# Folding the floor sums onto x by TensorE and ScalarE instead of VectorE, with another split of the high planes, five product buffers and written-out chunks

**Trace summary.** The page is one execution under the profiler, slowest core; times in us unless marked ns, Lnnn a source line. Parts: engine busy times, 40 slices in busy tenths (PEclk is TensorE's granted clock), DMA queues, the critical chain, the costliest instruction groups (busy, mean ns, idle before and its releaser), DMA issues.

```text
span 1430.6 us, 10474 instructions
## 1 busy us (share of the span) xinstructions
PE 611.9 (43%) x2654; PEld 321.1 (22%) x2654; DVE 1218.6 (85%) x1439; ACT 762.4 (53%) x553; POOL 450.9 (32%) x475
## 2 busy tenths in 40 slices
PE   0765159100025656565307741590000265555564
PEld 0332024000013333333203320240000133333332
DVE  5888099999879999999548880999998799989995
ACT  0441066222159998988304410662222599979984
POOL 2554032000035544545005530320000445434550
PEclk9998569655559999999758975796555689989998
DMA  7049800101133333332380498001011333373344
GB/s 277 0 49 116 100 0 0 67 0 67 67 126 106 91 95 102 95 99 77 78 198 0 53 112 99 1 0 67 0 67 67 127 104 98 89 207 89 108 119 125
DMA packets 17590, 119.62 MB, mean 84 GB/s; under 512 B 4896, under 2 KB 5152, under 8 KB 14752
## 3 DMA queue, kind: packets, MB, share of 16 engines
q1 hardware_dynamic: 7488, 67.32, 22.2%
q0 software_dynamic: 10080, 52.08, 12.7%
HBM read 61.97 MB, written 28.70 MB: 63 GB/s over the span
## 4 chain that ended last, share of the span: by engine, by line
DVE 56%; DMA 15%; issue 11%; PE 11%; SPq 3%; ACT 2%; POOL 2%; DVEq 1%; ACTq 0%; POOLq 0%
DVE work L950 23%; DVE work L360 12%; PE banks L1123 7%; DMA act_a<-shared 7%; DMA work<-factors,where 6%; PE banks L1186 3%; DVE work L1043 3%; DVE act_a L1055 3%; DVE shared L937 3%; SPq L442 2%; DVE work L1047 2%; DVE shared L902 2%; DVE act_a L831 1%; DVE work L1046 1%; DVE work L831 1%
## 5 line engine op out<-in xcount | busy, mean ns | idle before, releaser
L564 POOL DMA_INDIRECT work<-factors,where x126 | 259.7, 2061 | 593.2 <-DVE where L1031 349.1
L360 DVE SCALAR_TENSOR_TENSOR work<-work,weight,shared 128x2016 f32<-128x2016 f32 (+2 forms) x252 | 400.6, 1620 | 28.2 <-POOL work L577 21.3
L727 ACT ACTIVATE work<-work 128x2016 int16<-128x2016 f32 x168 | 315.0, 1876 | 87.0 <-DVE work L360 87.0
L950 DVE CUSTOM_DVE_ANT_1 work<-shared 128x4418 uint8<-128x4418 f32 (+2 forms) x68 | 323.2, 4812 | 0.1
L1186 PE MATMUL banks<-work,by_half 128*128 128x336 f16 x1008 | 188.1, 327 | 284.0 <-DVE work L1043 161.1
L731 ACT ACTIVATE work<-work 128x2016 f16<-128x2016 int8 x112 | 211.1, 1885 | 3.5
L1186 PE MATMUL banks<-work,by 128*128 128x336 f16 x1008 | 183.0, 321 | 0.0
L1186 PEld LDWEIGHTS banks<-work,by_half 128*128 128x128 f16 x1008 | 91.1, 103 | 376.4 <-DVE work L1043 195.6
L701 ACT ACTIVATE work<-shared 128x4704 int8<-128x4704 f32 x8 | 33.0, 4124 | 226.2 <-DVE stat L950 226.2
L783 DVE BATCH_NORM_STATS2 work<-shared x256 | 100.1, 460 | 30.3 <-DMA shared<-act_a 25.4
L1169 PE MATMUL banks<-stat,halfsum 128*128 128x90 f32 x4 | 1.5, 470 | 270.3 <-DVE stat L971 270.3
(11 more groups left out here) (150 smaller groups left out, 866.8 us busy)
## 6 DMA issues: line engine op xcount, KB each, us to landing
factors<-shared SPq DMA_DIRECT2D x8, 2352.0 KB, 7.0
act_a<-shared SPq DMA_DIRECT2D x32, 576.0 KB, 34.0
shared<-in_x_dram SPq DMA_DIRECT2D x2, 4608.0 KB, 18.5
shared<-act_a SPq DMA_DIRECT2D x16, 576.0 KB, 10.8
out_dram<-act_a SPq DMA_DIRECT2D x6, 1008.0 KB, 11.4
work<-factors,where POOLq DMA_INDIRECT x126, 5.0
out_dram<-act_a SPq DMA_DIRECT2D x2, 912.0 KB, 16.4
out_dram<-act_a SPq DMA_DIRECT2D x2, 336.0 KB, 4.0
```

The costliest lines, as they stand in the source:

```text
L360: eng.scalar_tensor_tensor(out=pt[:, m % NBUF, k0:k1 + 1, :], in0=wins, scalar=weight[:, j:j + 1], in1=f, op0=ALU.mult, op1=ALU.mult).then ...
L564: pool.indirect_dma_start(nb[:, n % NSLOT, at:at + size], None, kept[L].rearrange("p (e o) -> (p e) o", o=1), IndirectOffsetOnAxis(where[: ...
L727: act.activation(first.bitcast(I16), pt[:, m % NBUF].rearrange("p k e -> p (k e)"), ACT.Copy, bias=-0.5, scale=2.0).then_inc(s_q, 1)
L950: dve.tensor_tensor_reduce(out=spare[:, n % 2, 0:rows, 0:width], in0=fa[:, ca, ra:ra + rows, wa:wa + width], in1=fa[:, cb, rb:rb + rows, w ...
```

**Old kernel.**

| | us |
|---|---|
| median of 3 runs | 1431.85 (1430.13 to 1432.06) |
| profiled execution, its own time | 1432.43 |
| span of the profiled execution | 1430.6 |
| VectorE (DVE) busy | 1218.6 (85%) |
| ScalarE (ACT) busy | 762.4 (53%) |
| TensorE (PE) busy | 611.9 (43%) |
| GpSimd (POOL) busy | 450.9 (32%) |
| VectorE idle ahead of products (L360), of this put down to the gather | 28.2, 21.3 |
| mean granted TensorE clock | 0.79 of full |

**Reference program.**

```
def _conv_ref(x, ..., kernel_w, kernel_b):                      # L0, L2
    kern = einsum('bchw,fc->bfhw', x, kernel_w) + kernel_b      # f = 64 * 7
    return einsum('bchw,bokhw->bohw', x, kern.reshape(B, 64, 7, H, W))

def _motif_ref(feature):                                        # L1, L3; G = 16, K = 3, Cg = 4
    slices = [feature[:, :, ki:ki + Hm, kj:kj + Wm] for ki in range(K) for kj in range(K)]
    motif = stack(slices, axis=2).reshape(B, G, 9, Cg, L)
    ...                                                         # nearest neighbour u_max, count c_max
    motif_nn = take_along_axis(motif, u_max, axis=3)
    term = floor(motif * motif_nn * c_max / Cg)
    out_ser = motif * batch_mask + term
    ...
    for k in range(9):
        out[..., ki:ki + Hm, kj:kj + Wm] += ser2[:, :, :, k]    # fold
    return out

x = x + _conv_ref(_gn(x), ...);  x = x + _motif_ref(_gn(x))
x = x + _conv_ref(_gn(x), ...);  x = x + _motif_ref(_gn(x))
```

**Change tried.** TensorE gets per channel four half-precision matmuls that add a constant (two matrices of -4624 and -5780 against a plane of ones) and two fp32 matmuls of the identity with the rows of x. ScalarE then copies both banks over x (`summed`), in its own order ahead of the rounding of a later item. `onto_x` goes from VectorE. ScalarE makes the high plane of every odd item, six of twelve, and VectorE makes the other six. There are five product buffers, numbered through the chunks, and the loops over chunks on TensorE, ScalarE and VectorE are written out.

```diff
--- before.py
+++ after.py
@@ -40,7 +40,7 @@
 GR = CH + K - 1
 GT = GR * W + 4
 NSLOT = 3
-NBUF = 4
+NBUF = 5
 ITEMS = CG * K
 OUT_AFTER = (2, 5)
 LAG = 2
@@ -65,6 +65,8 @@
 BY = 1024.0
 ONE = 0x6400
 OFFSET = KK * (BY / 2 + (BY + HIGH) * 128)
+LESS = (4624.0, 5780.0)
+assert P * sum(LESS) == OFFSET
 
 
 def elem(i):
@@ -154,7 +156,7 @@
 STRIPS = 4
 WORK = 13120
 
-HIGH_ACT = [m for m in range(ITEMS) if m % K != K - 1]
+HIGH_ACT = [m for m in range(ITEMS) if m % 2]
 HIGH_VEC = [m for m in range(ITEMS) if m not in HIGH_ACT]
 LAST_C = [elem(CG * j + CG - 1)[0] for j in range(NJ)]
 NTILE = NCH * NJ
@@ -267,6 +269,8 @@
         later_image = sb("later_image", [P, 1])
         by_half = sb("by_half", [P, P], F16)
         by_128 = sb("by_128", [P, P], F16)
+        less = sb("less", [P, len(LESS), P], F16)
+        ones = sb("ones", [P, HB], F16)
         cover = sb("cover", [P, 5, 3])
         all_nine = sb("all_nine", [P, P])
 
@@ -357,12 +361,12 @@
             tile = nb[:, j % NSLOT, (K - 1 - ki) * W + K - 1 - k1:(K - 1 - ki) * W + K - 1 - k1 + CW]
             wins = bass.AP(tile.tensor, tile.offset, [tile.ap[0], (1, cnt), tile.ap[-1]])
             f = shared[:, bass.ds(t * CW + (m // K) * FA, CW)].unsqueeze(1).to_broadcast([P, cnt, CW])
-            eng.scalar_tensor_tensor(out=pt[:, m % NBUF, k0:k1 + 1, :], in0=wins, scalar=weight[:, j:j + 1], in1=f,
+            eng.scalar_tensor_tensor(out=pt[:, (t * ITEMS + m) % NBUF, k0:k1 + 1, :], in0=wins, scalar=weight[:, j:j + 1], in1=f,
                                      op0=ALU.mult, op1=ALU.mult).then_inc(s_p, 1)
 
-        def halves_of(m):
-
-            return [pt[:, m % NBUF].rearrange("p k e -> p (k e)")[:, n * K * CW // 2:(n + 1) * K * CW // 2]
+        def halves_of(t, m):
+
+            return [pt[:, (t * ITEMS + m) % NBUF].rearrange("p k e -> p (k e)")[:, n * K * CW // 2:(n + 1) * K * CW // 2]
                     for n in range(2)]
 
         def conv_group(pair, g):
@@ -467,6 +471,9 @@
             pool.memset(chanavg[:, :], 0.0)
             pool.memset(togroup[:, :, :], 0.0)
             pool.memset(eps[:, :], EPS)
+            pool.memset(ones[:, :], 1.0)
+            for n, value in enumerate(LESS):
+                pool.memset(less[:, n, :], -value)
 
 
             for half in range(HALVES):
@@ -720,19 +727,30 @@
                 inside(TERMS - 1)
                 for c in range(1, CG):
                     sign(c)
-                def chunk(t):
+                def summed(t, c):
+
+                    act.wait_ge(s_pe, t * ITEMS + (ITEMS * NCH * L + CRED_PE + K * (c + 1)))
+                    rows = act_a[:, bass.ds(t * CW + c * FA, CW)].rearrange("p (h e) -> p h e", h=2)
+                    act.activation(rows, banks[:, 2 * c:2 * c + 2, 0:HB], ACT.Copy).then_inc(s_xadd, 1)
+
+                def chunk(t, first_chunk):
                     for m in range(ITEMS):
-                        first, second = halves_of(m)
+                        c, rest = divmod(m - LAG - 4, K)
+                        if rest == 0 and (c >= 0 or not first_chunk):
+                            summed(t if c >= 0 else t - 1, c % CG)
+                        first, second = halves_of(t, m)
                         products_done(act, t, L, LAST_OF_M[m])
-                        act.activation(first.bitcast(I16), pt[:, m % NBUF].rearrange("p k e -> p (k e)"), ACT.Copy,
+                        act.activation(first.bitcast(I16), pt[:, (t * ITEMS + m) % NBUF].rearrange("p k e -> p (k e)"), ACT.Copy,
                                        bias=-0.5, scale=2.0).then_inc(s_q, 1)
                         if m in HIGH_ACT:
                             act.wait_ge(s_q, t * ITEMS + (ITEMS * NCH * L + m + 1))
                             act.activation(second.bitcast(F16), first.bitcast(I8)[:, 1::2], ACT.Copy,
                                            bias=BY + HIGH).then_inc(s_high, 1)
 
-                with act.Fori(0, NCH) as t:
-                    chunk(t)
+                for t in range(NCH):
+                    chunk(t, t == 0)
+                summed(NCH - 1, CG - 2)
+                summed(NCH - 1, CG - 1)
 
         @block.vector
         def _(dve):
@@ -1037,7 +1055,7 @@
 
                 def floors(t, m):
 
-                    first, second = (part.bitcast(U16) for part in halves_of(m))
+                    first, second = (part.bitcast(U16) for part in halves_of(t, m))
                     if m in HIGH_ACT:
                         dve.wait_ge(s_high, t * len(HIGH_ACT) + (len(HIGH_ACT) * NCH * L + HIGH_ACT.index(m) + 1))
                         dve.tensor_scalar(first, first, LOW, ONE, ALU.bitwise_and, ALU.bitwise_or).then_inc(s_fl, 1)
@@ -1047,22 +1065,10 @@
                         dve.tensor_scalar(first, first, 8, ONE | HIGH, ALU.logical_shift_right, ALU.bitwise_xor)\
                             .then_inc(s_fl, 1)
 
-                def onto_x(t, c):
-                    dve.wait_ge(s_pe, t * ITEMS + (ITEMS * NCH * L + CRED_PE + K * (c + 1)))
-                    rows = act_a[:, :].rearrange("p (c e) -> p c e", c=CG)[:, c, bass.ds(t * CW, CW)]\
-                        .rearrange("p (h e) -> p h e", h=2)
-
-                    dve.scalar_tensor_tensor(out=rows, in0=banks[:, 2 * c:2 * c + 2, 0:HB], scalar=-OFFSET, in1=rows,
-                                             op0=ALU.add, op1=ALU.add).then_inc(s_xadd, 1)
-
                 def finish(t, m, first):
 
                     if m >= LAG or not first:
                         floors(t if m >= LAG else t - 1, (m - LAG) % ITEMS)
-
-                    c, rest = divmod(m - LAG - 4, K)
-                    if rest == 0 and (c >= 0 or not first):
-                        onto_x(t if c >= 0 else t - 1, c % CG)
 
                 def chunk(t, first):
                     for g, (m, *_) in enumerate(GROUPS):
@@ -1072,13 +1078,10 @@
 
                 dve.wait_ge(s_cover, 2 * (L + 1))
                 dve.wait_ge(s_xterm, CRED_TERM + TERMS * (L + 1))
-                chunk(0, True)
-                with dve.Fori(1, NCH) as t:
-                    chunk(t, False)
+                for t in range(NCH):
+                    chunk(t, t == 0)
                 for m in range(ITEMS - LAG, ITEMS):
                     floors(NCH - 1, m)
-                onto_x(NCH - 1, CG - 2)
-                onto_x(NCH - 1, CG - 1)
 
 
                 dve.wait_ge(s_xadd, CRED_XADD + CG * NCH * (L + 1))
@@ -1185,10 +1188,17 @@
                                     at = k * CW + h * HB
                                     ins = pe.matmul(banks[:, 2 * c + h, 0:HB], lhs[:, :], part.bitcast(F16)[:, at:at + HB],
                                                     start=(K * ki + k == 0 and lhs is by_half),
-                                                    stop=(K * ki + k == KK - 1 and lhs is by_128))
+                                                    stop=False)
+                        if ki == K - 1:
+                            for n in range(len(LESS)):
+                                for h in range(2):
+                                    pe.matmul(banks[:, 2 * c + h, 0:HB], less[:, n, :], ones[:, :], start=False, stop=False)
+                            for h in range(2):
+                                rows = act_a[:, bass.ds(t * CW + c * FA + h * HB, HB)]
+                                ins = pe.matmul(banks[:, 2 * c + h, 0:HB], ident[:, :], rows, start=False, stop=True)
                         ins.then_inc(s_pe, 1)
 
-                with pe.Fori(0, NCH) as t:
+                for t in range(NCH):
                     chunk(t)
```

**After the run.** Faster: a run takes 1.7% less time than it did.

| | before | after |
|---|---|---|
| median (lowest to highest), us | 1431.95 (1430.13 to 1434.69) | 1408.41 (1406.55 to 1409.31) |
| ratio, 95% interval | | 0.9832 (0.9819 to 0.9844) |
| span of the profiled execution, us | 1430.6 | 1407.5 |
| VectorE busy, us | 1218.6 | 1191.9 |
| ScalarE, TensorE busy, us | 762.4, 611.9 | 747.5, 684.1 |

The account below looks back on a forecast made before the run. VectorE was taken to bound the product stage: 1431.85 us less 26.6 of VectorE work, less 4 for the fifth buffer, plus 3 for layer ends, about 1404, plus 2 for waits. Predicted 1406 us, range 1398 to 1417.

Parts of the forecast that it names:

- the sum: Whole kernel: 1431.85 - 26.6 - 4 + 3 = about 1404 us, plus 2 us for waits, predicted 1406 us.
- What bounds the stage: Product stage: VectorE without gaps; 43.1 us removed, 16.5 added, net 26.6 us all on the path; channel 10.08 to about 9.6.
- ScalarE: Product stage: loses two 1.88 us copies per chunk, gains four PSUM copies of 0.73; about 36 of 38.4 us, tight but holds.
- TensorE: Product stage: 16 half-precision matmuls at 0.16 us and 8 fp32 under 0.5, about 29 us per chunk; last item 1.6 us later.
- The fifth buffer: Product buffers: gives a channel's last product some 3 us more, ends most of 6.9 us of non-gather waits; 4 us in the sum.
- The ends: End of each layer: the adds come in series, 2 x 1.6 us more, entered as +3 us.
- Writing out the chunks: Chunk loops: gives almost nothing, since the boundaries cost about 0.1 us.
- The gather: Product stage: its waits stay; 2 us added for waits that a busier ScalarE or the gather brings.
- The way to slower: Product stage: TensorE's clock falls to two thirds, some 43 us per chunk, or written-out code stalls engines; 1470 us; slower 0.05.

**Why the prediction was right, and which term it mis-sized.**

The main cause: the fold's move takes 43 us of work off VectorE, which had no slack in the steady part of the product stage, the new split gives 16.5 back, and the fifth buffer keeps TensorE's longer turn from being waited for. The profile has 26.7 us less VectorE work (1218.6 to 1191.9) and the median 23.5 us less time (1431.95 to 1408.41). With the fold put back on VectorE and all else as changed the kernel took 1445.3 us; with the change but four buffers it took 1444.9 us. Both are slower than before. The number came out closer than the terms did: the sum priced the ends of the two stages about 4 us too low and the fifth buffer's gain about 3 us too low, and the second error hid most of the first.

- **What bounds the stage.** The prediction said VectorE, with no gap between its instructions, and that a channel falls from 10.08 us to about 9.6. It fell to 9.55. The net of 26.6 us (56 folds at 0.77 less 28 plane operations at 0.59) was measured as 26.7 of busy time. But not all of it was on the path, as the prediction had it. Four of the 56 folds, 3.1 us, lay behind the last products of the two layers, where VectorE waited for TensorE anyway or where ScalarE's copy takes as long. The measured prices of the parts, with one of them put back, were 36.9 us for the fold's move, and 43.1 less these 3.1 and less 3.3 for the added passes at the ends is 36.7; and 20.9 us for the split. 2.3 of the 4.4 us between that and 16.5 are waits that the split brings (1.0 at the ends, 1.3 for the gather); the other 2.1 are a product stage that happened to start later, within the spread of that start.
- **ScalarE.** Forecast: about 36 us of a chunk of 38.4, tight but enough. Measured: 37.5 of 40 us, which is 36 of 38.2, and a PSUM copy of 672 columns took 0.71 us where 0.73 was estimated. How tight was shown by one run: with eight of twelve high planes on ScalarE as before the change, it was busy 39.7 of 40 us, set the pace itself, and the kernel took 1413.4 us. So the even split is the better end of the trade by about 5 us, not by 16.5 either way. By the Trainium skill, "ScalarE: Activation LUTs", section "Rules for kernel authors", additions and the like belong on VectorE, which is up to about three times as fast per element in bf16. No run here shows that factor. In this kernel the addition went to TensorE, a fold had held VectorE 0.77 us, the fp32 copy that is left holds ScalarE 0.61 us (489.39 to 490.00), and what decided was that VectorE was the full one.
- **TensorE.** Forecast: about 29 us per chunk and 1.6 us added to a channel's last item. Measured: 30 of 40 us, 28.5 per chunk, and 1.7 us (four half-precision matmuls in 0.57 us, then two fp32 ones in 1.12). Mis-sized here is the fp32 matmul: the prediction had it under 0.5 us, by dividing a group's busy time by its count, but the profile records each fp32 matmul as two, and it took 0.56 us for 336 columns against 0.14 for a half-precision one. That is about four times, as "FP8 and Floating Point Precision" in the Trainium skill, section "TensorE Precision Notes", has it: true fp32 takes four passes.
- **The fifth buffer.** Forecast: it covers the delay and ends most of the 6.9 us that products waited for engines other than GpSimd, 4 us in the sum. It ended all of them, 6.8 us. What the prediction undersold is how much hangs on it: taking it away cost 8.2 us with the work divided as before, and 36.5 us with it divided as after. Nothing in the sum told that the gain would be gone without it.
- **The ends.** This is the term of the sum that was mis-sized most. Forecast: the passes in series at the end of each layer, 2 x 1.6 = 3.2 us more. VectorE's waits there rose by 7.4 us (for the transfer of the seam, which closes a layer, +9.0; for TensorE -3.8; for ScalarE +2.2). From the last product's start to VectorE's addition at the seam the first layer went from 11.98 to 13.72 us and the second from 11.58 to 13.74, together 3.9; with the four folds that the sum had already taken off, this makes 7.0. The passes themselves were priced well: the fold's move has 3.3 of the 3.9. What was left out is 0.9 for the split, since the last item now needs two passes of ScalarE (with the fold on VectorE but the new split the ends were 12.09 and 12.10 us, against 11.64 and 11.66 with the old one), and the four folds.
- **Writing out the chunks.** Forecast: almost nothing. Alone it gave 1432.6 us against 1433.2, ratio 0.9996 (0.9981 to 1.0010).
- **The gather.** The prediction allowed 2 us for added waits; those for GpSimd's tiles rose by 2.7 us (21.3 to 24.0). That a faster VectorE asks for the tiles sooner fits this: with VectorE slowed by four buffers they were 20.9 us.
- **The way to slower.** The prediction feared a lower clock of TensorE under the fp32 passes. It did not come. In windows of 40 to 45 us the granted clock was 0.79 and 0.83 at the start of the two stages, then 1.00 in most and 0.91 to 0.96 in the others, and no product waited for TensorE.

Term by term, forecast against trace: VectorE's work -26.6 and -26.7 us, its waits for TensorE ahead of products -4 and -6.8, the ends +3 and +7.4, other waits +2 and +2.7. The forecast terms make -25.6 us and the measured ones -23.4, where the medians differ by 23.5. So the mechanism was right, and that the sum of 1406 us came within 2.4 us of 1408.4 is in part luck.

**What to carry to other kernels.**

Price a move of work by what it takes off the full engine, then compute two more numbers before believing it: the load of the engine that gets the work, and the new turnaround of the buffer between them. Here, with ScalarE at 39.7 of 40 us, 28 VectorE operations less (16.5 us) brought 14.7 us more waits and a time 5 us longer, and 1.7 us more turnaround with four buffers cost more than the whole move gained. A buffer that looks worth little before a change can be what the change stands on, so it has to be priced in the kernel after and not in the one before. And count what is taken off only where the engine is full: at the end of a stage it may be waiting anyway, and four of the 56 folds here shortened nothing.

**What the runs showed of the hardware.**

- A short wait cost VectorE about 0.1 us more than the idle time that the profile names: with four buffers a VectorE instruction after a wait of 0.82 us started 1.51 us after the one before it (1140.81 to 1142.32), where the distance without a wait is 0.59 us. The rows show where it goes: the instruction before lasted 0.68 us, of which 0.09 is otherwise overlapped by the next one, and the profile counts the idle time from its end.
- All nine waits of products for TensorE in the kernel before were 0.64 to 0.88 us long. Ahead of each TensorE had run at its lower clock: for about 3.3 us (two times six matmuls in about 1.66 us each) ahead of seven of them, and for three times six at the start of each stage, after it had idled 28 us. A fifth buffer took the cost of such falls away without taking the falls away: with five buffers and written-out chunks alone the granted clock was 0.83 in each window of 40 us from 490 to 610 us, where the kernel before had 0.92 to 0.97, and 0.77 against 0.79 as a mean over the whole execution. Yet no product waited for TensorE in that run.
